# Second sequence's keys turned in the score stage, last head projected by tokens, loads reordered

**Trace summary.** The page is one execution under the profiler, slowest core; times in us unless marked ns, Lnnn a source line. Parts: engine busy times, 40 slices in busy tenths (PEclk is TensorE's granted clock), DMA queues, the critical chain, the costliest instruction groups (busy, mean ns, idle before and its releaser), DMA issues.

```text
span 137.0 us, 2221 instructions; the slowest of 8 cores (131.8 to 137.0 us)
## 1 busy us (share of the span) xinstructions
PE 125.0 (91%) x781; PEld 116.9 (85%) x781; DVE 77.3 (56%) x191; ACT 60.6 (44%) x124; POOL 23.7 (17%) x31
## 2 busy tenths in 40 slices
PE   6969999989399999799999999999999999999940
PEld 6959899789399989799998999999988989889820
DVE  0008572767325534786844333636786797867772
ACT  3010454647157770230556559599416543333300
POOL 8903109132399300000000000000011000000000
PEclk9999999999869999999999999999999999999997
DMA  3999999807988994899999999990000000000004
GB/s 86 197 315 291 313 133 329 260 34 190 274 169 295 258 266 113 249 287 314 276 323 312 313 319 350 335 416 32 0 2 2 0 0 5 0 0 0 0 5 124
DMA packets 8696, 24.62 MB, mean 180 GB/s; under 512 B 1114, under 2 KB 3140, under 8 KB 8420
## 3 DMA queue, kind: packets, MB, share of 16 engines
q1 hardware_dynamic: 7690, 21.44, 51.7%
q0 software_dynamic: 288, 1.55, 4.1%
q10 hardware_dynamic: 706, 1.46, 3.7%
HBM read 22.51 MB, written 1.02 MB: 172 GB/s over the span
## 4 chain that ended last, share of the span: by engine, by line
PE 66%; DMA 20%; DVE 6%; issue 2%; ACT 2%; POOLq 1%; POOL 0%; ACTq 0%; SPq 0%; DVEq 0%
PE ps L642 16%; PE ps L685 12%; DMA kv_table<-tab 9%; PE ps L700 7%; PE ps L587 7%; DMA windows_ctx<-ctxT_dram 6%; DMA windows<-kv_table,idx 5%; PE ps L614 4%; PE ps L634 4%; PE ps L480 3%; PE ps L569 3%; PE ps L602 2%; PE ps L546 2%; PE ps L539 2%; DVE x_rows L1250 1%
## 5 line engine op out<-in xcount | busy, mean ns | idle before, releaser
L642 PE MATMUL ps<-out_head,w_o 128*128 128x200 f32 x128 | 24.0, 333 | 0.0
L642 PEld LDWEIGHTS ps<-out_head,w_o 128*128 128x128 f32 x128 | 21.9, 190 | 0.2 <-issue 0.2
L685 PE MATMUL ps<-x_normT,ffn_hi 128*128 128x400 f32 (+1 forms) x96 | 17.9, 333 | 0.0
L685 PEld LDWEIGHTS ps<-x_normT,ffn_hi 128*128 128x128 f32 x96 | 16.4, 189 | 0.8
L844 ACT ACTIVATE low_halves<-ffn_raw 128x1536 bf16<-128x1536 uint16 x11 | 16.3, 1477 | 0.3
L1022 DVE TENSOR_REDUCE q_nope<-ps 128x200 f32<-128x400 f32 x16 | 9.1, 574 | 12.3 <-PE ps L539 12.2
L415 POOL TENSOR_TENSOR ln_rstd<-ln_var,ln_power 100x1 f32<-100x1 f32 x4 | 2.3, 582 | 62.4 <-DVE ln_var L992 62.4
L853 ACT ACTIVATE q_lat<-ps 128x200 f32<-128x200 f32 x16 | 8.0, 515 | 8.7 <-PE ps L546 8.7
L700 PE MATMUL ps<-ffn_hi,hidden_parts 128*100 128x512 f32 x44 | 11.7, 394 | 0.0
L1034 DVE CAST ffn_hi<-ffn_raw 128x1536 fp32r<-128x1536 f32 x11 | 10.2, 952 | 1.2 <-ACT low_halves L844 1.2
L496 PE MATMUL ps<-warm 128*128 128x200 f32 x38 | 9.5, 409 | 1.1 <-DVE warm L1171 1.1
(11 more groups left out here) (127 smaller groups left out, 221.1 us busy)
## 6 DMA issues: line engine op xcount, KB each, us to landing
ffn_raw<-ffn_w_dram SPq DMA_DIRECT2D x11, 768.0 KB, 18.6
w_o<-wo_dram SPq DMA_DIRECT2D x4, 768.0 KB, 7.1
windows_ctx<-ctxT_dram SPq DMA_DIRECT2D x4, 384.0 KB, 10.1
w_uq_a<-uq_a_dram SPq DMA_DIRECT2D x4, 256.0 KB, 13.6
w_ukT<-ukT_dram SPq DMA_DIRECT2D x4, 256.0 KB, 14.7
w_o<-wo_dram SPq DMA_DIRECT2D x1, 1024.0 KB, 7.4
w_uv<-uv_dram SPq DMA_DIRECT2D x1, 1024.0 KB, 7.7
gathered<-windows SPq DMA_DIRECT2D x24, 36.0 KB
```

What stands on the lines that cost most here:

```text
L642: last = pe.matmul(bank(4 + m), wo[:, h, m * P:(m + 1) * P], oh[h % 2][:, :], start=(h == 0), stop=(h == H - 1), skip_group_check=True)
L685: last = pe.matmul(ps[:, which * LEAD + c % LEAD, 2 * LQ * seqs.start:2 * LQ * seqs.stop], wt[:, at:at + P], rounded_or(exact, x1T[:, k, s ...
```

**Starting point.**

- Time, median of 3 runs: 138.65 us (138.24 to 139.71)
- Profiled execution: 138.84 us, its slowest core 2: span 137.0 us
- Spans of cores 0 to 7: 134.3, 136.1, 137.0, 132.6, 133.1, 131.8, 136.7, 133.0 us
- TensorE busy on core 2: 125.0 us (91%)
- VectorE, ScalarE busy on core 2: 77.3 us, 60.6 us
- Core 2, TensorE waits for the windows, once: 2.2 us, until 36.42
- Core 2, granted clock, 34 to 38 us and 38 to 41 us: 0.79, 0.71 of 2.4 GHz
- Core 2, TensorE waits for the first `prob_wide`: 0.7 us
- Core 2, DMA in 50.4 to 72.0 us: share 0.86, 262 GB/s
- Core 2, DMA in 72.0 to 95.4 us: share 0.89, 304 GB/s

**Reference program.**

```python
q_c = layernorm(x) @ W_dq                         # 192
q_nope, q_rope = q_c @ W_uq, rope(q_c @ W_qr)      # 16 heads of 128 and 64
kv_c = ctx @ W_kvc                                # 128
k_rope = rope(kv_c @ W_kr)
k_nope, v = kv_c @ W_uk, kv_c @ W_uv
scores = (q_nope . k_nope + q_rope . k_rope) / sqrt(192)
attn = softmax(scores where seg_id - 8 <= key <= seg_id)   # 9 keys per query
x = x + (attn @ v) @ W_o
h = layernorm(x)
x = x + ((silu((h @ gate_w.T) * gate_s) * ((h @ up_w.T) * up_s)) @ down_w.T) * down_s
```

**Change tried.** The second sequence's four key units leave the query stage and run around the first two score steps, one of them copied by VectorE; the first sequence's units start at head 13 instead of 9. The low parts of the rotary query weights are made in four pieces instead of two. SyncE issues the output weights and `w_uv` earlier, and only the gathers of two of the five steps ahead of the FFN weights: the others stand between FFN chunks. Head 15 is no longer added to the transposed sum: VectorE adds x, loaded transposed, and TensorE makes rows from head 15 and from the turned sum in the same bank. The second sequence's last transposes move into the first gate product.

```diff
-UNIT_HEADS = (9, 10, 11, 12, 13, 14, 15, H)
+UNIT_HEADS = (13, 14, 15, H)
+FFN_BETWEEN = {1: (0, 1), 2: (2, 3), 3: (4, 5)}
+QR_PARTS = 4
...
-                for s in range(STEPS):
-                    hs = slice(wo_heads(s)[0], wo_heads(s)[-1] + 1)
-                    sp.dma_start(wo[:, hs, :], a["wo"][:, hs, :]).then_inc(wo_in[s], 16)
-                    spread(s)
+                for s in range(2):
+                    load_out_heads(s)
+                spread(0)
+                sp.wait_ge(win_in[1], 16)
+                for s in range(2, STEPS):
+                    load_out_heads(s)
                 load(uv[:, :, :], "uv", uv_in)
-                load(down_s[:, :], "down_s", ds_in)
-
+                spread(1)
                 sp.wait_ge(l_mm, H)
...
-                for c in range(IC):
-                    if c == IC - 5:
-
-                        sp.wait_ge(key_mm, SEQS * UNITS)
-                        for s in range(STEPS):
-                            sp.wait_ge(gath[s], gathered(s))
+                for s in range(1, STEPS):
+                    if s > 1:
+                        spread(s)
+                    for c in FFN_BETWEEN.get(s, ()):
+                        load(ffn_raw[c][:, :], f"ffn_w{c}", ffn_in[c])
+                load(yT[:, :, :], "xT", xT_in)
+                sp.wait_ge(key_mm, SEQS * UNITS)
+                for s in range(STEPS):
+                    sp.wait_ge(gath[s], gathered(s))
+                for c in range(6, IC):
                     load(ffn_raw[c][:, :], f"ffn_w{c}", ffn_in[c])
+                load(down_s[:, :], "down_s", ds_in)
...
                 scores(0)
+                turn_keys(1, 0)
                 scores(1)
+                for u in range(1, UNITS):
+                    turn_keys(1, u)
                 turn_probs(0)
                 scores(2)
                 turn_probs(1)
+                scores(3)
                 values(0)
-                scores(3)
                 scores(4)
...
+                def last_head_rows(s):
+
+                    if s == 0:
+                        pe.wait_ge(oh_dve, H // 2)
+                    pe.wait_ge(y_dve, s + 1)
+                    pe.matmul(ps[0:LQ, ROW_BANKS[s], :], oh[(H - 1) % 2][:, s * LQ:(s + 1) * LQ], wo[:, H - 1, :],
+                              start=True, stop=False, skip_group_check=True)
...
-                    project(h)
+                    if h < H - 1:
+                        project(h)
                 flag_product()
-                turn_back()
+                for s in range(SEQS):
+                    last_head_rows(s)
+                    turn_back(s)
...
+                        if c == 0 and seqs.start == 1 and ks[0] == 0:
+                            turn_norm(1, 1, x1n, X1_BANKS)
...
-                keep_warm(5, 4)
+                keep_warm(6, 7)
                 turn_norm(1, 0, x1n, X1_BANKS)
-                keep_warm(1, 4)
-                turn_norm(1, 1, x1n, X1_BANKS)
...
+                dve.wait_ge(xT_in, 16)
+                for m in range(KC):
+                    dve.wait_ge(o_last, m + 1)
+                    dve.tensor_tensor(yT[:, m, :], bank(4 + m), yT[:, m, :], ALU.add).then_inc(y_dve, 1)
```

More of the change, by code:

```diff
@@ L62 @@
 GATHER = 112
-UNIT_HEADS = (9, 10, 11, 12, 13, 14, 15, H)
+UNIT_HEADS = (13, 14, 15, H)
 TURNS = ((0, 5), (5, WIN))
 UNITS = 2 * len(TURNS)
-CHECKS = {0: (0,), 2: (1,), 4: (2,), 6: (3, 4), 8: (5,), 10: (6, 7), 12: (8, 9), 14: (10,)}
-ROUNDS = {1: (0,), 3: (1,), 5: (2,), 7: (3,), 9: (4, 5), 11: (6,), 13: (7, 8), 15: (9, 10)}
+CHECKS = {0: (0,), 2: (1, 2), 4: (3,), 6: (4, 5), 8: (6,), 10: (7, 8), 12: (9,), 14: (10,)}
+ROUNDS = {1: (0,), 3: (1,), 5: (2, 3), 7: (4,), 9: (5, 6), 11: (7,), 13: (8, 9), 15: (10,)}
 LEAD = 3
@@ L76 @@
 LAST_PARTS = ((0, slice(0, D)), (1, slice(0, D // 2)), (1, slice(D // 2, D)))
-BACK_BANKS = ((2, 3), DOWN_BANK + 1)
-X1_BANKS = ((0, 1), (2, 4))
+ROW_BANKS = (4, 5)
+FLAG_BANK = 1
+X1_BANKS = ((0, 1), (2, 6))
 ROPE_LAG = 5
 UQ_PARTS = 4
+QR_PARTS = 4
+QR_HIGHS = (1, 3, 7, 10)
+QR_LOWS = (2, 4, 8, 11)
+FFN_BETWEEN = {1: (0, 1), 2: (2, 3), 3: (4, 5)}
 WARM = 200
@@ L266, in build @@
         small, idx_ok, edge_ok, dq_twice, uq_low = sems("small idx_ok edge_ok dq_twice uq_low")
-        rot_cs, rot_ok, key_mm, key_ok = sems("rot_cs rot_ok key_mm key_ok")
+        rot_cs, rot_ok, key_mm, key_ok, key_dve = sems("rot_cs rot_ok key_mm key_ok key_dve")
         s_mm, s_red, s_in, s_max, s_sub, s_exp, s_sum, s_inv, s_pn, pf_ok = sems(
@@ L271, in build @@
         p_mm, pt_ok, av_mm, lat_dve, lat_act = sems("p_mm pt_ok av_mm lat_dve lat_act")
-        v_mm, oh_act, oh_dve, o_mm, o_last, y_act, y_dve, back_mm, x1_ok, x1_kept = sems(
-            "v_mm oh_act oh_dve o_mm o_last y_act y_dve back_mm x1_ok x1_kept")
+        v_mm, oh_act, oh_dve, o_mm, o_last, y_dve, xT_in, row_mm, x1_kept = sems(
+            "v_mm oh_act oh_dve o_mm o_last y_dve xT_in row_mm x1_kept")
         fill_ok, warm_ok, g_sum_ok, u_sum_ok, scaled_ok = sems("fill_ok warm_ok g_sum_ok u_sum_ok scaled_ok")
@@ L323, in gathered, with key_unit @@
             return 16 * (SG + sum(g * GQ < LQ < (g + 1) * GQ for g in step_groups(s)))
-        def key_unit(u):
-            return u // len(TURNS), range(*TURNS[u % len(TURNS)]), 6 + u % 2
+        def key_unit(s, u):
+            return u // len(TURNS), range(*TURNS[u % len(TURNS)]), 4 + u if s else 6 + u % 2
         with nc.Block() as block:
@@ L348, in load_heads, with load_out_heads @@
                     sp.dma_start(w[:, hs, :], a[name][:, hs, :]).then_inc(done[i], 16)
+                def load_out_heads(s):
+                    hs = slice(wo_heads(s)[0], wo_heads(s)[-1] + 1)
+                    sp.dma_start(wo[:, hs, :], a["wo"][:, hs, :]).then_inc(wo_in[s], 16)
                 def load_context(s, half):
@@ L550, in rope @@
                         pe.wait_ge(qr_in[i // (H // 4)], 16)
-                        pe.wait_ge(qr_lo, i // (H // 4) + 1)
+                    if i % (H // 2 // QR_PARTS) == 0:
+                        pe.wait_ge(qr_lo, i // (H // 2 // QR_PARTS) + 1)
                     if i >= 2:
@@ L557, in turn_keys @@
                 def turn_keys(s, u):
-                    part, offsets, b = key_unit(u)
+                    part, offsets, b = key_unit(s, u)
                     if u == 0:
@@ L564, in turn_keys @@
                         pe.wait_ge(rot_ok, 2 * s + 2)
-                    if s * UNITS + u >= 2:
-                        pe.wait_ge(key_ok, s * UNITS + u - 1)
+                    if s == 0 and u >= 2:
+                        pe.wait_ge(key_ok, u - 1)
+                    if s == 1 and u == 2:
+                        pe.wait_ge(key_ok, UNITS)
                     for n, j in enumerate(offsets):
@@ L578, in scores @@
                         pe.wait_ge(l_ok, H)
-                    pe.wait_ge(key_ok, UNITS if (s + 1) * ST <= LQ else SEQS * UNITS)
+                    if (s + 1) * ST <= LQ:
+                        pe.wait_ge(key_ok, UNITS)
+                    else:
+                        pe.wait_ge(key_ok, SEQS * UNITS - 1)
+                        pe.wait_ge(key_dve, 1)
                     for g in range(SG):
@@ L642, in project, with turn_back @@
                         last = pe.matmul(bank(4 + m), wo[:, h, m * P:(m + 1) * P], oh[h % 2][:, :],
-                                         start=(h == 0), stop=(h == H - 1), skip_group_check=True)
-                        if h == H - 1:
+                                         start=(h == 0), stop=(h == H - 2), skip_group_check=True)
+                        if h == H - 2:
                             last.then_inc(o_last, 1)
-                    if h < H - 1:
+                    if h < H - 2:
                         last.then_inc(o_mm, 1)
-                def turn_back():
-                    for m in range(KC):
[L652 to L662, removed]
+                def last_head_rows(s):
[4 more added lines that the diff above has]
+                              start=True, stop=False, skip_group_check=True)
+                def turn_back(s):
+                    for m in range(KC):
+                        pe.wait_ge(y_dve, m + 1)
+                        last = pe.matmul(ps[0:LQ, ROW_BANKS[s], m * P:(m + 1) * P], yT[:, m, s * LQ:(s + 1) * LQ], ident,
                                          start=False, stop=(m == KC - 1), skip_group_check=True)
-                    last.then_inc(back_mm, 1)
+                    last.then_inc(row_mm, 1)
                 def rounded_or(exact, parts):
@@ L695, in down @@
                     for s in range(SEQS):
-                        if c == 0 and s == 1:
-                            pe.wait_ge(x1_kept, 1)
                         for n, done in ((0, h_hi_ok), (1, h_lo_ok)):
@@ L717, in flag_product @@
                     pe.wait_ge(any_step, 2)
-                    pe.matmul(ps[0:1, 1, 0:1], low_any[:, :], low_any[:, :], start=True, stop=True).then_inc(any_mm, 1)
```

(58 more changed lines are left out.)

**Forecast.** TensorE was taken to bound the kernel nearly everywhere, with the reordered SyncE loads deciding. 138.65 + 4 (late gathers) + 1 (clock) + 0.7 (last head) minus some overlap on other cores gave about 142.8 us, range 136.8 to 146.0.

**After the run.** The edit cost 11.0% of the run time.

The changed kernel takes 154.68 us (median of 4, 153.94 to 157.84) against 139.18 us (138.24 to 139.96) of the kernel before on the same chip: 1.110 times, 95% interval 1.098 to 1.122. The kernel before ran at 138.97 and 139.03 us beside the two sets of experiments. Times are medians of all runs, while the ratios with an interval leave out the slow runs, those over 1.5% above the fastest of their kernel or with one die behind the other at a lower clock, so that a ratio is not always the quotient of two medians.

The account below looks back on a forecast made before the run.

Parts of the forecast that it names:

- the place of the gathers in SyncE's queue: SyncE's loads: last gathers stand behind w_o, w_uv and six FFN chunks on one in-order queue; expected to decide, slower by over 1% 0.60.
- the arrival of the last gathers: Value stage: 10,600 KB at 2.2 us per 768 KB end near 73, so the stage ends some 4 us later, around 74.5.
- The prediction's other figure: Same queue at the 262 GB/s of the score stage: the last gathers end near 80 us.
- The clock behind the halt: Behind the late value products: idle TensorE granted a lower clock for a while, about 1 us.
- Whatever was gained ahead of it: Before the value products: late cores could gain 3 to 4 us from later key work, but the stage still ends 4 us later.
- The 0.7 us wait for the first probabilities: Score stage, core 2: TensorE's 0.7 us standstill before the first probability transposes, to be filled by the second sequence's transposes.
- The last head: Behind the value stage: last head by tokens and second normalised sequence turned inside the first gate product, 0.5 to 1 us lost.
- projecting it by tokens: Output projection: saves little, as both row groups still pass TensorE in turn and VectorE must first add four 128x200 tiles.
- the 0.56 us of those transposes: Second normalised sequence, before the change: its 0.56 us of transposes and the copies behind them were hidden.
- The strongest counter-case: Queue has unused room between 39 and 61 us, gathers arrive in time, late cores' waits vanish: 137.0 us; faster by over 1% 0.25.

**Why the direction was right and the time was not.**

**The main cause is the place of the gathers in SyncE's queue.** The change issues the row gathers of the value stage behind FFN weight chunks on one queue. On the slowest core TensorE then stood still for 5.8 us ahead of the values of steps 3 and 4, the last two of five, 5.1 of them for their gathers and 0.7 for ScalarE's copy of probabilities; on the others it stood 4.1 to 8.5 us. The stage from scores to first heads grew from 21.0 to 29.2 us on the slowest core. With only the order of the transfers changed, the kernel before went from 138.97 to 151.14 us; with only that order put back, the changed kernel took 143.81 instead of 154.68 us. With all gathers ahead of the FFN chunks, but still behind the output weights, that stage is at 21.8 us on every core and the kernel took 144.65 us, so the FFN chunks did it. The prediction named this cause and the side on which the time would end.

The Trainium skill, "DMA: Bandwidth & Descriptors", section on queues, rings and completion order, says that SyncE's transfers use one row of rings, each consumed in ring order. By that rule a small copy issued late waits for what is ahead of it, and the trace agrees: the last gathers landed at 80.33 us, 7.5 us after their issue ended, and the waiting value products began at 80.34.

**The step that failed is the arrival of the last gathers.** From the first issue of output weights at 38.6 us the prediction let the queue need until 73, 34 us, by the bytes ahead of the gathers at the rate of the FFN chunks before, 768 KB in 2.2 us (349 GB/s), and settled on values of step 4 about 4 us late, near 74.5 us. They began at 80.34 on the slowest core. On all eight cores that way took 40.0 to 43.2 us, at 281 to 304 GB/s; on the slowest 41.5 us, with 12.1 MB at 292 GB/s. So the bytes were nearly right and the rate was too high: the 349 GB/s were taken from one landing to the next, while the bytes moved before from 72.0 to 95.4 us, nearly the same stretch, made 304 GB/s. An estimate with that figure, the same bytes and the same 2 us each for older loads and latency ends near 78 us. The prediction's other figure, by the 262 GB/s of the score stage before, was 80 us and fell on the result by luck: somewhat fewer bytes than came, at a lower rate than they came at. Along the way the slowest core moved 277 GB/s from 40 to 50 us, 348 to 60, 290 to 65, 329 to 70 and 326 to 75; in the last 5 us, with the gathers still on their way, it moved 199 GB/s with the DMA engines busy for 54% of the time. Why they were half idle there stays open. The prediction also reckoned from one core with late windows and for step 4 alone: on the six cores with early windows, where the last gathers landed at 72.4 to 77.2 us, the values would have come earlier too, and they waited up to 8.5 us over the steps.

**The clock behind the halt was put at 1 us; it costs 2 to 3.** The granted clock fell to 0.50 from 80 to 84 us and 0.52 from 84 to 88, that is 1.2 GHz. The projection stage grew from 30.52 to 32.62 us, and the ten value products ahead of it took 2.47 us where the ten before the halt took 1.35. With twenty idle products in front of the waiting value products the clock stayed at 1.00 from 70 to 82 us on the core looked at, the projection was at 30.53 us on every core, and the kernel took 152.73 instead of 154.68 us, though the runs of the two overlap a little and some of the idle products outlasted the wait. The Trainium skill, "TensorE: Matmul & The Clock Gate", section on HAM oscillation, tells of products that start at half rate behind a wait for DMA; the trace agrees, with 0.50 behind a halt of 3.68 us.

**"Whatever was gained ahead of it" hid a loss.** The prediction expected late cores to gain 3 to 4 us ahead of the value products, since the key transposes no longer wait for the windows at head 9. But SyncE issues the last quarter of the query weights only once those windows have landed, and TensorE needs them at head 12. Before, no core waited more than 0.4 us for them, since TensorE stood at head 9 while they came in; now it goes on to head 12 and halts there, 5.7 us on the slowest core, with the clock down again. From the landing of the first windows to the first score took 16.9 us there, against 14.0 on the slowest core before. With the transfers' order put back and the weights issued ahead of the wait, that halt is gone and the latest core starts its scores at 46.9 us instead of 51.2. In the time no gain is shown: 141.84 us against 143.81 with the wait, but two of the four runs with the wait, 140.23 and 142.32 us, are as quick. Cores whose windows come early do gain in the query stage (13.9 to 15.2 us from windows to first score on five of them, most of them 15.3 to 16.0 before).

**Moving the second sequence's keys into the score stage isn't free there.** The 0.7 us wait for the first probabilities went away, but with the order put back the stage took 21.78 us on every core, against 21.01: 1.55 us of transposes moved in, and the scores wait 0.5 us for VectorE's copy of keys. Ahead of the stage the first scores wait 0.7 us for ScalarE's copy of keys, where before they waited 0.3 for its copy of queries.

**The last head was put at 0.5 to 1 us lost; it loses 1.7, and 3.3 on some cores.** As the prediction said, projecting it by tokens gains nothing: the way from the first heads to the root of the second norm is 30.53 us at best, 30.52 before. From there to the end it takes 34.3 us instead of 32.57. The second sequence's normalised rows start 2.6 us behind the first root instead of 2.1, and their transposes stand inside the first gate product, where TensorE halts twice for 0.66 us. The prediction called the 0.56 us of those transposes hidden before; the row that it read stands in the chain that ended last, so they were not. With this part of the change, the finer rotary weights and the earlier checks alone the kernel took 142.15 us beside 139.03; the runs overlap, but the 1.7 us are there on every core of every kernel that has the part. It is the surest rest of the loss that the order doesn't explain.

**A part of the change that the prediction left out costs time once the gathers are in time.** ScalarE checks some FFN chunks up to two heads earlier than before. In the changed kernel it does not wait for a chunk on any core. With the transfers' order put back it does, 6 to 8 us in all on every core once the query weights also come early, and then TensorE waits up to 2.7 us for ScalarE's copies of heads and the projection takes 31.6 to 33.5 us instead of 30.5, at full clock. No run has the old checks with the rest of the change, so this stays the likely cause and not a shown one.

**The strongest counter-case fell.** It was that the queue had room enough for the gathers to be in time, and the time 137.0 us. The room was there (262 GB/s in the score stage before, 348 in the best stretch after), but it was filled with FFN weights that nothing needed until after the values.

**What to carry to other kernels.**

On a queue that delivers in order, what the next stage waits for goes ahead of bulk weights for a later one, even where a gap in the transfers looks wasted; size the arrival with the mean rate of the whole stretch and everything that shares it, not with that of a burst. Before a wait is moved back, look for the next wait on the same event: here a transfer issued behind that event stood three heads further on. A halt of TensorE is priced with the half clock behind it, and a time that is the slowest of eight cores pays that price when one core has it.

**What the runs showed that had not been expected.**

Behind two halts of 0.66 us, 2.1 us apart from start to start of the products behind them, the granted clock fell on some cores: on two of eight with the order and the keys put back, the 24 records of gate and up products took 5.66 instead of 4.08 us, with a clock of 0.69 from 106 to 110 us on one of them. Over all traces it is 10 of the 48 cores that run the new last head, with 35.9 us for the FFN part, and none of the 16 that run the old one. Why those cores and not the others, whose halts are alike to 0.01 us, stays open; the kernel before has one halt of 0.33 us there and took 4.74 us for its 32 records on all eight.

SyncE itself was held up once the queue was long: a gather took it 0.68 us to issue as a rule, before and after, but one took 3.76 us in the changed kernel, and the six of step 2 7.33 us instead of 4.26.
